# Other slots for the side stages of a state-space scan, with TensorE's columns of two neighbouring slots held near 1300

### What is the reference?

```python
h = tok(x, W, bias, ln1_g, ln1_b, ln2_g, ln2_b)
h = concatenate([h, txt], axis=1)                  # 32 x 273 x 256
# attn, on x_sub = every second token: 137 steps, D = 256, S = 64
x_proj, gate = split(rmsnorm(x_sub) * g_norm @ w_in.T + b_in, 2)
def step(h, xt):
    h = tanh(h * A + xt[:, :, None] * Bm)
    return h, h @ Cm.sum(axis=0) + Dv * xt
out = (ys * silu(gate)) @ w_out.T + b_out          # each row used for two tokens
h = h + attn(layernorm(h))
# ffn, HIDDEN = 768
h = h + (silu(x @ wg.T) * (x @ wu.T)) @ wd.T       # x = layernorm(h)
```

### Which lines change?

Only the slots in `PLAN` are other ones. The stages, their parts, their order within a stage, the tail tables and all code stay. The entries of TensorE, before and after (a gate or up part counts 352 to 416 columns, attn, embed and down parts 1024, xa_turn, fx_turn and proj parts 512 to 832); the entries of the other engines move with them by some slots:

```diff
...
-    ("tok_affine", "pool", 1, 1, (291,)), ("xa_turn", "pe", 1, 0, (6,)), ("xaT", "act", 1, 0, (9,)), ("proj", "pe", 1, 0, (12, 14, 16, 18)),
...
-    ("embed", "pe", 2, 0, (20, 22, 24, 26, 28, 30, 36, 38, 40, 42, 44, 46)), ("tok_in", "dve", 2, 0, (33, 35, 35, 59, 61, 61)),
...
-    ("ln_stats", "dve", 2, 0, (43, 43)), ("ln_rstd", "pool", 2, 0, (443,)), ("xa", "pool", 2, 0, (465,)), ("xa_turn", "pe", 2, 0, (48,)),
-    ("xaT", "act", 2, 0, (51,)), ("proj", "pe", 2, 0, (54, 56, 58, 60)), ("x_out", "act", 2, 0, (63, 65)), ("x_hi", "pool", 2, 0, (681,)),
...
-    ("embed", "pe", 3, 0, (72, 74, 76, 78, 80, 82, 96, 98, 102, 106, 108, 118)), ("tok_in", "dve", 3, 0, (85, 87, 87, 121, 123, 123)),
...
-    ("ln_stats", "dve", 3, 0, (95, 95)), ("ln_rstd", "pool", 3, 0, (981,)), ("xa", "pool", 3, 0, (1011,)), ("xa_turn", "pe", 3, 0, (104,)),
-    ("xaT", "act", 3, 0, (107,)), ("proj", "pe", 3, 0, (110, 112, 114, 116)), ("x_out", "act", 3, 0, (119, 121)), ("x_hi", "pool", 3, 0, (1232,)),
...
-    ("ln_rstd", "pool", 4, 0, (1426,)), ("xa", "pool", 4, 0, (1453,)), ("xa_turn", "pe", 4, 0, (148,)), ("xaT", "act", 4, 0, (151,)),
-    ("proj", "pe", 4, 0, (154, 156, 158, 160)), ("x_out", "act", 4, 0, (163, 165)), ("x_hi", "pool", 4, 0, (1672,)), ("x_lo", "pool", 4, 0, (1685,)),
...
-    ("xa", "pool", 5, 0, (1924,)), ("xa_turn", "pe", 5, 0, (198,)), ("xaT", "act", 5, 0, (201,)), ("proj", "pe", 5, 0, (204, 204, 208, 208)),
...
-    ("gate_z", "pool", 0, 0, (496,)), ("attn", "pe", 0, 0, (61, 62, 64)), ("resid", "dve", 0, 0, (67, 69, 71, 73, 75)),
-    ("res_rstd", "pool", 0, 0, (762,)), ("fx", "pool", 0, 0, (787, 796)), ("fx_turn", "pe", 0, 0, (88, 90)), ("fxT", "act", 0, 0, (93,)),
...
-    ("gate", "pe", 0, 0, (99, 100, 100, 101, 111, 113, 115, 117, 128, 128, 129, 130)),
-    ("up", "pe", 0, 0, (103, 105, 107, 109, 119, 121, 125, 127, 143, 145, 147, 149)), ("silu", "act", 0, 0, (103, 123, 133)),
...
-    ("down", "pe", 0, 0, (120, 150, 162, 122, 152, 164)), ("out", "dve", 0, 0, (167, 169)), ("gate_y", "pool", 1, 0, (999,)),
-    ("gate_z", "pool", 1, 0, (1021,)), ("attn", "pe", 1, 0, (123, 124, 126)), ("resid", "dve", 1, 0, (129, 131, 133, 135, 137)),
-    ("res_rstd", "pool", 1, 0, (1382,)), ("fx", "pool", 1, 0, (1407, 1416)), ("fx_turn", "pe", 1, 0, (144, 146)), ("fxT", "act", 1, 0, (149,)),
...
-    ("gate", "pe", 1, 0, (155, 157, 159, 161, 170, 170, 171, 172, 178, 178, 179, 180)),
-    ("up", "pe", 1, 0, (163, 165, 167, 169, 183, 184, 184, 185, 189, 191, 193, 195)), ("silu", "act", 1, 0, (167, 175, 183)),
...
-    ("down", "pe", 1, 0, (190, 194, 202, 192, 196, 206)), ("out", "dve", 1, 0, (209, 211)), ("gate_y", "pool", 2, 0, (1479,)),
-    ("gate_z", "pool", 2, 0, (1495,)), ("attn", "pe", 2, 0, (153, 166, 168)), ("resid", "dve", 2, 0, (171, 173, 175, 177, 179)),
-    ("res_rstd", "pool", 2, 0, (1802,)), ("fx", "pool", 2, 0, (1827, 1836)), ("fx_turn", "pe", 2, 0, (186, 188)), ("fxT", "act", 2, 0, (191,)),
...
-    ("gate", "pe", 2, 0, (197, 198, 199, 200, 209, 211, 213, 214, 220, 220, 221, 223)),
-    ("up", "pe", 2, 0, (200, 201, 203, 207, 215, 216, 216, 217, 225, 227, 229, 231)), ("silu", "act", 2, 0, (203, 217, 227)),
...
-    ("down", "pe", 2, 0, (222, 230, 240, 224, 232, 242)), ("out", "dve", 2, 0, (245, 247)), ("gate_y", "pool", 3, 0, (2011,)),
-    ("gate_z", "pool", 3, 0, (2027,)), ("attn", "pe", 3, 0, (205, 210, 212)), ("resid", "dve", 3, 0, (215, 217, 215, 217, 219)),
-    ("res_rstd", "pool", 3, 0, (2202,)), ("fx", "pool", 3, 0, (2227, 2236)), ("fx_turn", "pe", 3, 0, (226, 228)), ("fxT", "act", 3, 0, (231,)),
...
-    ("gate", "pe", 3, 0, (237, 238, 238, 239, 245, 246, 246, 247, 258, 258, 259, 260)),
-    ("up", "pe", 3, 0, (241, 243, 244, 244, 251, 253, 255, 257, 261, 262, 263, 264)), ("silu", "act", 3, 0, (241, 249, 263)),
...
-    ("down", "pe", 3, 0, (254, 270)), ("down", "pe", 3, 3, (256, 272)), ("gate_y", "pool", 4, 0, (2452,)), ("gate_z", "pool", 4, 0, (2467,)),
-    ("attn", "pe", 4, 0, (249, 250, 252)), ("resid", "dve", 4, 0, (255, 257, 255, 257, 259)), ("res_rstd", "pool", 4, 0, (2602,)),
-    ("fx", "pool", 4, 0, (2627, 2636)), ("fx_turn", "pe", 4, 0, (266, 268)), ("fxT", "act", 4, 0, (271,)), ("fx_hi", "pool", 4, 0, (2732,)),
...
-    ("find_large", "dve", 0, 0, (89, 89)), ("count_large", "pe", 0, 0, (91,)), ("flag", "dve", 0, 0, (93,)),
...
+    ("tok_affine", "pool", 1, 1, (236,)), ("xa_turn", "pe", 1, 0, (5,)), ("xaT", "act", 1, 0, (7,)), ("proj", "pe", 1, 0, (10, 12, 14, 16)),
...
+    ("embed", "pe", 2, 0, (18, 20, 22, 24, 26, 28, 36, 38, 40, 42, 44, 48)), ("tok_in", "dve", 2, 0, (31, 33, 33, 53, 59, 61)),
...
+    ("ln_stats", "dve", 2, 0, (41, 41)), ("ln_rstd", "pool", 2, 0, (423,)), ("xa", "pool", 2, 0, (445,)), ("xa_turn", "pe", 2, 0, (46,)),
+    ("xaT", "act", 2, 0, (49,)), ("proj", "pe", 2, 0, (52, 54, 56, 58)), ("x_out", "act", 2, 0, (61, 63)), ("x_hi", "pool", 2, 0, (653,)),
...
+    ("embed", "pe", 3, 0, (69, 70, 72, 74, 76, 78, 90, 92, 96, 102, 112, 114)), ("tok_in", "dve", 3, 0, (81, 83, 83, 117, 119, 119)),
...
+    ("ln_stats", "dve", 3, 0, (91, 91)), ("ln_rstd", "pool", 3, 0, (931,)), ("xa", "pool", 3, 0, (953,)), ("xa_turn", "pe", 3, 0, (98,)),
+    ("xaT", "act", 3, 0, (101,)), ("proj", "pe", 3, 0, (104, 106, 108, 110)), ("x_out", "act", 3, 0, (113, 115)), ("x_hi", "pool", 3, 0, (1172,)),
...
+    ("ln_rstd", "pool", 4, 0, (1416,)), ("xa", "pool", 4, 0, (1438,)), ("xa_turn", "pe", 4, 0, (146,)), ("xaT", "act", 4, 0, (149,)),
+    ("proj", "pe", 4, 0, (152, 154, 156, 158)), ("x_out", "act", 4, 0, (161, 163)), ("x_hi", "pool", 4, 0, (1652,)), ("x_lo", "pool", 4, 0, (1665,)),
...
+    ("xa", "pool", 5, 0, (1919,)), ("xa_turn", "pe", 5, 0, (194,)), ("xaT", "act", 5, 0, (197,)), ("proj", "pe", 5, 0, (200, 200, 205, 208)),
...
+    ("gate_z", "pool", 0, 0, (522,)), ("attn", "pe", 0, 0, (55, 60, 62)), ("resid", "dve", 0, 0, (65, 67, 69, 71, 73)),
+    ("res_rstd", "pool", 0, 0, (742,)), ("fx", "pool", 0, 0, (767, 776)), ("fx_turn", "pe", 0, 0, (83, 84)), ("fxT", "act", 0, 0, (87,)),
+    ("fx_hi", "pool", 0, 0, (901,)), ("fx_lo", "pool", 0, 0, (915,)), ("gate", "pe", 0, 0, (94, 94, 95, 99, 107, 109, 111, 116, 124, 124, 125, 126)),
+    ("up", "pe", 0, 0, (100, 100, 101, 105, 116, 117, 118, 118, 126, 127, 128, 128)), ("silu", "act", 0, 0, (103, 119, 129)),
...
+    ("down", "pe", 0, 0, (130, 134, 144, 132, 136, 148)), ("out", "dve", 0, 0, (151, 153)), ("gate_y", "pool", 1, 0, (972,)),
+    ("gate_z", "pool", 1, 0, (987,)), ("attn", "pe", 1, 0, (119, 120, 122)), ("resid", "dve", 1, 0, (125, 127, 129, 131, 133)),
+    ("res_rstd", "pool", 1, 0, (1342,)), ("fx", "pool", 1, 0, (1367, 1376)), ("fx_turn", "pe", 1, 0, (140, 142)), ("fxT", "act", 1, 0, (145,)),
...
+    ("gate", "pe", 1, 0, (151, 151, 153, 157, 166, 166, 167, 168, 176, 176, 177, 178)),
+    ("up", "pe", 1, 0, (159, 164, 164, 165, 169, 169, 170, 170, 179, 179, 180, 180)), ("silu", "act", 1, 0, (159, 171, 181)),
...
+    ("down", "pe", 1, 0, (172, 186, 190, 174, 188, 192)), ("out", "dve", 1, 0, (195, 197)), ("gate_y", "pool", 2, 0, (1501,)),
+    ("gate_z", "pool", 2, 0, (1517,)), ("attn", "pe", 2, 0, (154, 160, 162)), ("resid", "dve", 2, 0, (165, 169, 171, 173, 175)),
+    ("res_rstd", "pool", 2, 0, (1762,)), ("fx", "pool", 2, 0, (1787, 1796)), ("fx_turn", "pe", 2, 0, (182, 184)), ("fxT", "act", 2, 0, (187,)),
...
+    ("gate", "pe", 2, 0, (195, 196, 196, 197, 202, 202, 203, 204, 210, 210, 211, 212)),
+    ("up", "pe", 2, 0, (198, 198, 199, 208, 213, 213, 220, 220, 225, 225, 226, 226)), ("silu", "act", 2, 0, (199, 207, 215)),
...
+    ("down", "pe", 2, 0, (216, 232, 236, 218, 234, 238)), ("out", "dve", 2, 0, (241, 243)), ("gate_y", "pool", 3, 0, (1992,)),
+    ("gate_z", "pool", 3, 0, (2007,)), ("attn", "pe", 3, 0, (204, 206, 214)), ("resid", "dve", 3, 0, (217, 219, 217, 219, 221)),
+    ("res_rstd", "pool", 3, 0, (2222,)), ("fx", "pool", 3, 0, (2247, 2256)), ("fx_turn", "pe", 3, 0, (228, 230)), ("fxT", "act", 3, 0, (233,)),
...
+    ("gate", "pe", 3, 0, (240, 240, 241, 242, 248, 248, 249, 250, 256, 257, 258, 259)),
+    ("up", "pe", 3, 0, (242, 243, 244, 244, 251, 256, 258, 260, 265, 265, 266, 266)), ("silu", "act", 3, 0, (245, 253, 261)),
...
+    ("down", "pe", 3, 0, (261, 271)), ("down", "pe", 3, 3, (262, 272)), ("gate_y", "pool", 4, 0, (2452,)), ("gate_z", "pool", 4, 0, (2467,)),
+    ("attn", "pe", 4, 0, (250, 252, 254)), ("resid", "dve", 4, 0, (257, 259, 257, 259, 261)), ("res_rstd", "pool", 4, 0, (2622,)),
+    ("fx", "pool", 4, 0, (2647, 2656)), ("fx_turn", "pe", 4, 0, (268, 269)), ("fxT", "act", 4, 0, (271,)), ("fx_hi", "pool", 4, 0, (2732,)),
...
+    ("find_large", "dve", 0, 0, (85, 85)), ("count_large", "pe", 0, 0, (87,)), ("flag", "dve", 0, 0, (89,)),
```

More of the change, by code:

```diff
@@ L96 @@
 PLAN = (
-    ("tok_in", "dve", 0, 3, (37, 39, 39)), ("tok_rstd", "pool", 0, 1, (425,)), ("tok_norm", "pool", 0, 1, (487,)),
-    ("tok_affine", "pool", 0, 1, (507,)), ("raw_stats", "dve", 1, 2, (5, 7)), ("raw_stats", "dve", 1, 5, (9,)), ("raw_rstd", "pool", 1, 1, (102,)),
```

(93 more changed lines are left out.)

7 lines of the change are left out of this document (removed).

### What does the profiler show before the change?

The page is one execution under the profiler, slowest core; times in us unless marked ns, Lnnn a source line. Parts: engine busy times, 40 slices in busy tenths (PEclk is TensorE's granted clock), DMA queues, the critical chain, the costliest instruction groups (busy, mean ns, idle before and its releaser), DMA issues.

```text
span 235.7 us, 7400 instructions; the slowest of 8 cores (234.3 to 235.7 us)
## 1 busy us (share of the span) xinstructions
PE 216.6 (92%) x2974; PEld 145.3 (62%) x2974; DVE 171.7 (73%) x461; ACT 149.5 (63%) x405; POOL 95.8 (41%) x192
## 2 busy tenths in 40 slices
PE   8998859998989898899998999999999999999992
PEld 4467636654556454567754687557775666656791
DVE  7448777868977888666788767987678678775642
ACT  5365235688898998565776757766657766665230
POOL 6022358173655344702437612184307242264440
PEclk9999985999999999999999999999999999999999
DMA  6984269952100120000020001110000200000102
GB/s 154 250 230 129 54 145 301 263 170 38 54 3 4 39 34 0 3 3 0 26 44 10 4 3 35 28 38 3 3 0 28 43 17 21 21 0 3 36 3 60
DMA packets 12081, 13.55 MB, mean 57 GB/s; under 512 B 7621, under 2 KB 9096, under 8 KB 12045
## 3 DMA queue, kind: packets, MB, share of 16 engines
q1 hardware_dynamic: 10585, 10.38, 17.7%
q0 software_dynamic: 432, 2.36, 3.5%
q10 hardware_dynamic: 1028, 0.31, 0.8%
HBM read 10.80 MB, written 2.24 MB: 55 GB/s over the span
## 4 chain that ended last, share of the span: by engine, by line
PE 64%; DVE 18%; ACT 9%; issue 5%; POOL 3%; DVEq 0%
PE U L1128 17%; PE Y L1143 12%; DVE U L652 9%; ACT h L906 5%; PE PRE L1216 4%; PE EMB L1191 4%; PE UP L1270 3%; PE POSTS L1298 3%; PE POSTS L1299 3%; PE GATE L1270 3%; ACT excess L916 3%; PE EMB L1235 2%; PE UP L1078 2%; PE UP L1271 2%; PE GATE L1271 2%
## 5 line engine op out<-in xcount | busy, mean ns | idle before, releaser
L652 DVE TENSOR_TENSOR U<-h,U 128x256 f32<-128x256 f32 x274 | 114.7, 426 | 40.3 <-ACT h L906 36.9
L906 ACT ACTIVATE h<-U 128x256 f32<-128x256 f32 x274 | 104.5, 383 | 55.0 <-PE U L1128 49.9
L1128 PE MATMUL U<-x_diag,b_st 128*128 128x64 f16 x1096 | 83.2, 200 | 11.5 <-DVE U L652 7.4
L1128 PEld LDWEIGHTS U<-x_diag,b_st 128*128 128x128 f16 x1096 | 58.3, 99 | 49.0 <-DVE U L652 38.9
L1143 PE MATMUL Y<-h,read_st 128*32 128x128 f32 x1096 | 59.3, 289 | 0.1
L1143 PEld LDWEIGHTS Y<-h,read_st 128*32 128x32 f32 x1096 | 21.7, 109 | 8.6 <-ACT h L906 0.4
L1068 POOL CAST act_h<-act 128x400 f16<-128x400 f32 (+3 forms) x15 | 7.6, 507 | 23.1 <-DVE act L838 23.1
L1191 PE MATMUL EMB<-w_st,x_in 128*100 128x256 f32 (+1 forms) x48 | 15.6, 408 | 0.0
L1298 PE MATMUL POSTS<-down_w,act_h 128*100 128x256 bf16 (+3 forms) x60 | 15.3, 280 | 0.0
L1299 PE MATMUL POSTS<-down_w,act_l 128*100 128x256 bf16 (+3 forms) x60 | 15.0, 275 | 0.0
L1270 PE MATMUL UP<-fx_h,up_w 128*128 128x200 f16 (+3 forms) x60 | 14.8, 254 | 0.2 <-DVE act L838 0.2
(11 more groups left out here) (185 smaller groups left out, 332.5 us busy)
## 6 DMA issues: line engine op xcount, KB each, us to landing
w_st<-W SPq DMA_DIRECT2D x2, 384.0 KB, 5.6
gate_w<-w_gate POOLq DMA_DIRECT2D x1, 768.0 KB, 11.8
up_w<-w_up POOLq DMA_DIRECT2D x1, 768.0 KB, 15.4
down_w<-w_down POOLq DMA_DIRECT2D x1, 768.0 KB, 16.6
x_in<-xT SPq DMA_DIRECT2D x1, 624.0 KB, 12.4
raw<-xtok SPq DMA_DIRECT2D x1, 624.0 KB
x_in<-xT SPq DMA_DIRECT2D x2, 300.0 KB, 10.6
raw<-xtok SPq DMA_DIRECT2D x2, 300.0 KB
```

Of the source, the lines that this page charges most:

```text
L652: dve.tensor_tensor(U[p][:, 0:PART].rearrange("p (l b) -> p l b", b=B), h[:, before % RING, cols_of(p)].rearrange("p (l b) -> p l b", b=B) ...
L906: sc.activation(h[:, t % RING, cols_of(p)], U[p][:, 0:PART], ACT.Tanh, scale=1.0 / U_SCALE).then_inc(squashed, 1)
L1128: mm = pe.matmul(U[p][:, k * CHUNK * B:(k + 1) * CHUNK * B], b_st[:, c, :], x_diag[g % 2][:, c, :, tb:tb + B], start=False, stop=True, ski ...
```

### What were the times without the change?

| | |
|---|---|
| time, median of 3 runs | 237.65 us (237.34 to 237.78) |
| the profiled execution's own time | 237.54 us |
| its span on the slowest core | 235.7 us (cores 234.3 to 235.7) |
| PE busy | 216.6 us (92%) |
| DVE busy | 171.7 us (73%) |
| ACT busy | 149.5 us (63%) |
| POOL busy | 95.8 us (41%) |
| the chain that ended last | PE 64%, DVE 18%, ACT 9%, issue 5%, POOL 3% |

### What happened to the run time?

Run time went up by 1.5%.

The changed kernel takes 241.43 us (median of 5 runs, 240.99 to 242.14) against 237.65 us before (median of 5 runs beside it): ratio 1.0154, 95% interval 1.0136 to 1.0172, so slower by 1.5%. The profiled execution took 241.54 us with a span of 239.9 us.

What follows compares the result with a forecast made beforehand. Full scan steps were taken as bounded by TensorE, empty ones by the ring of VectorE's product, TensorE's drives and ScalarE's tanh. A 1.3 us gain less 0.2 us gave 236.5 us, range 234.9 to 238.5 us.

Steps and rivals of the forecast that it cites:

- the start was taken to keep its work: Before the scan: the start, like the tail and the DMAs, was to keep its work; no time change counted.
- the half-granted clock at 34 to 40 us: Early in the scan: the stretch of half-granted clock was to stay; no time change counted.
- Six matmuls of zeros fewer: In the scan: filler matmuls, issued where two slots hold under 384 columns, were to go from 26 to 20.
- The tail behind the scan: After the scan: its work was to stay the same; no time change counted.
- The gain in the scan: In the scan: columns moved from steps of about 1400 into empty steps; 1.3 us gained, 0.2 us taken off.
- six steps that are no longer empty: In the scan: six fewer empty steps, each taking two portions of 400 columns at 0.11 us, give 1.3 us.
- gate and up parts that stand two in a slot: Slots 169, 170, 179 and 180: doubled parts hold up the drive behind them; 0.2 us taken off the gain.
- full step: In the scan: two slots with one down and one up part, 1424 columns, bounded by TensorE at 1.35 us.
- the empty slots 131 to 142: In the scan: slots without side work before; the new plan was to put down, attention and transposes there.
- The rival named: In the scan: side-work bursts delay the next drive, 0.1 us in some 20 slots, giving 238.7 us; slower had chance 0.28.

### Why was the prediction wrong?

**The main cause.** The forecast was 1.1 us less, 236.5 us, and at most 238.5 us; the change made the kernel 3.8 us slower (237.65 to 241.43 us) because of two things outside the scan's balance. TensorE stays longer at 1.2 GHz at the start of the scan: up to 13.7 us on some cores instead of at most 6.8 us. With two matmuls of zeros added in slots 10 and 12 the changed kernel took 237.78 us; with only the code moved it took 239.56 us, so the long low clock is worth 1.8 us, net of what the two matmuls cost. And the code behind the branch came to lie so that TensorE reaches its last instruction late: six matmuls in a branch that never runs took the changed kernel from 241.43 to 239.56 us, 1.9 us. Together that is 3.65 of the 3.78 us. The time is that of the slowest of eight cores, so a long low clock on one of them is enough; in the profiled execution the cores with 13.7 us had spans of 239.1 to 239.9 us, and those with 3.4 us 235.6 to 236.5 us.

**The step that failed: the start was taken to keep its work, and the half-granted clock at 34 to 40 us to stay as it was.** The forecast took the low clock as a given of the kernel, when the table has a part in how long it lasts. Nor does the start keep its work: the slots 0 to 19 hold 5024 columns of side work instead of 4000, an embed part more. Before, a step with a matmul of zeros at 1.2 GHz took 1.45 us, and one was there in slots 8 and 10. After, the four fp32 projections of group 1 stand in slots 10 to 16; beside them none is issued, as they count as columns. At 1.2 GHz four matmuls of such a projection take 1.16 us where they take 0.58 at 2.4 GHz, and a step 2.1 us. The timeline of the slowest core after, at half clock:

```profile
39.12 0.40 PE L1127 MATMUL U<-x_diag,b_st 128*128 128x64 f16 x4
39.33 1.16 PE L1215 MATMUL PRE<-xaT,in_w 128*128 128x100 f32 x4
...
41.22 0.40 PE L1127 MATMUL U<-x_diag,b_st 128*128 128x64 f16 x4
41.42 1.16 PE L1215 MATMUL PRE<-xaT,in_w 128*128 128x100 f32 x4
...
43.31 0.40 PE L1127 MATMUL U<-x_diag,b_st 128*128 128x64 f16 x4
43.52 1.16 PE L1215 MATMUL GATE<-xaT,in_w 128*128 128x100 f32 x4
```

The trace counts TensorE as busy for 3.00 of 3.00 us there, and yet the clock stays low. In the kernel before, without its matmuls of zeros in slots 8 and 10, the time rose from 237.65 to 240.43 us, with no stage moved. What in these matmuls counts, their 16-bit form or their length without a pause, is open; no run took them apart.

The Trainium skill, "TensorE: Matmul & The Clock Gate", Part 1, says that the clock follows how busy the array has lately been and that the moment differs between runs of one kernel. On the second the traces agree, and show it between cores too: before, one core had no low stretch at the start of the scan, three had 3.4 us and four 6.8 us in one and the same execution. The first can't be read off the busy time of the trace, which was full at a granted clock of 0.50.

**Six matmuls of zeros fewer were counted as room won.** The count of 20 was right. But they are not padding to be saved: two of them added in slots 10 and 12 held up the matmul behind them by 0.17 to 0.30 us each and gave 1.8 us back.

**The tail behind the scan was taken to keep its work and so its time: right on the work, wrong on the time.** From the last tanh to the last matmul both kernels take the same, and the stores leave equally late; the end of TensorE's program came 2.0 us later, behind a fetch of code. The executed program is 12 instructions shorter (six matmuls of zeros and their weight loads). Where its code lies no trace shows; but TensorE's last semaphore came 1.44 us after the second fetch had ended, and before it didn't wait for that fetch, so in the changed kernel an edge between two fetched pieces probably lies between TensorE's drain and this semaphore. Two instructions more (the kernel with group 1's projections two slots later, 238.29 us) were enough to bring the end back to 19.5 us behind the last tanh. The Trainium skill, "Runtime: NRT & Kernel Launch", section "Instruction fetch mechanics", says that a taken branch whose target isn't at hand forces a fetch before execution goes on, and that code comes in blocks of 16 KiB whose crossing is mostly hidden. The traces agree with the first as far as they go: TensorE's drain behind the branch came 1.49 and 1.48 us after a fetch of code had ended. On the second they show a case that isn't hidden, with 2.07 us between the other engines' end and TensorE's.

**The gain in the scan: the forecast sum of 1.1 us came, by luck.** It was put at 1.3 us for six steps that are no longer empty, less 0.2 us for gate and up parts that stand two in a slot. On the slowest core of each, the slots 20 to 273 took 170.1 us before and 169.0 us after, 1.1 us less. The mechanism was there: a step with one part of 1024 columns and one of 352 to 416 took 1.37 us (the median of 30 such steps), a step with 1024 columns alone 1.25 us (the median of 49 after). The tanh starts of slots 190 and 192, before and then after, show one such step losing its second part (1.37 and 1.25 us):

```profile
159.66 0.38 ACT L906 ACTIVATE h<-U 128x256 f32<-128x256 f32 x1 [0.41 <-PE U L1128]
...
161.03 0.38 ACT L906 ACTIVATE h<-U 128x256 f32<-128x256 f32 x1
```

```profile
162.23 0.38 ACT L905 ACTIVATE h<-U 128x256 f32<-128x256 f32 x1 [0.29 <-PE U L1127]
...
163.48 0.38 ACT L905 ACTIVATE h<-U 128x256 f32<-128x256 f32 x1 [0.26 <-PE U L1127]
```

But both terms were too small. The forecast's two readings were a bit off: its full step took 1.36 us by its rows, not 1.35, and what the new table puts in the empty slots 131 to 142 are down parts and transposes, while the attention parts stand at 119, 120 and 122. What counts more, the 30 steps that were full before took 2.3 us less in all, where 1.3 us had been counted, and the other steps 1.1 us more, where 0.2 us had been. At the doubled parts that the forecast named, in the slots 169, 170, 179 and 180, the steps grew by less than 0.1 us; the loss lies elsewhere, as in the steps of slots 150 (1.26 to 1.59 us) and 264 (1.25 to 1.56 us), which got 800 and 832 columns in their second slot.

**The rival named, bursts of side work that delay the next drive, did not decide, but it was at work.** After, 13 steps have 700 or more columns in their second slot and took 2.2 us more in all than steps of 1.25 us would; before, there were five, with 0.8 us. So bursts probably ate a good part of the 2.3 us. With the code moved and the zeros in place they are all still there, and the time is that of before. Neither the rival nor the rest of the sum held a loss by the clock or by the place of the code, which is why the range ended at 238.5 us.

**Why no net gain is left even then.** With both faults taken away the changed kernel took 237.78 us against 237.65 us. Its slots 20 to 273 took 169.0 us on average over the cores (170.1 before), but the slots 0 to 20 took 14.8 us (13.8 before), and the two cancel. Those first slots hold one embed part more and the two added matmuls of zeros; what each costs was not measured.

### What carries over to other kernels?

When stages are moved early in a kernel, look at the row of the granted clock first, on every core and not only the mean, and ask what the engine does while it is low: a filler matmul that looks like waste can be what brings the clock back. Where the metric is the slowest of several cores, compare the cores of one run with each other; cores with a short low stretch show what the change does apart from the clock. And before a difference of 1 to 2 us at the very end is explained, compare the time from the last real instruction to the end, since code that never runs can move it. And where a sum comes out right, add up its terms from the trace all the same: here 1.3 less 0.2 us was 2.3 less 1.1 us.

### What was not expected of the hardware?

- Six matmuls in a branch that is never taken changed the time by 1.9 us (241.43 to 239.56 us).
- A TensorE that the trace shows as busy throughout (3.00 of 3.00 us from 40 to 43 us and from 43 to 46 us) stayed at half clock all the while, with fp32 matmuls of 100 and 128 columns and fp16 ones of 64.
- The same program had, in one execution, cores with 3.4 us and cores with 13.7 us of low clock; slots 0 to 20 took 13.6 us on one and 18.2 us on the other.
